# A graph network on one core: gating two pairs ahead in the third stage, and adding the edge bias on VectorE in the first two

**Profiler page.** The page is one execution under the profiler, slowest core; times in us unless marked ns, Lnnn a source line. Parts: engine busy times, 40 slices in busy tenths (PEclk is TensorE's granted clock), DMA queues, the critical chain, the costliest instruction groups (busy, mean ns, idle before and its releaser), DMA issues. The chain is left out here.

```text
span 1653.2 us, 31051 instructions
## 1 busy us (share of the span) xinstructions
PE 1246.2 (75%) x7674; PEld 937.3 (57%) x7675; DVE 931.5 (56%) x2251; ACT 500.2 (30%) x1106; POOL 1027.0 (62%) x1068
## 2 busy tenths in 40 slices
PE   3591299998888865399989998657777777777774
PEld 2490277776667754277777776445444444444443
DVE  8898466665556544344444443844555555555557
ACT  2770033333333220133333333042222222222221
POOL 6277777777777067777777777127555555655620
PEclk9795599999999976699999999968999999999997
DMA  7634388887777243488888887035565555666631
GB/s 199 188 100 113 92 238 246 253 243 220 227 222 230 75 99 95 128 248 234 236 240 239 234 244 221 26 122 163 164 170 163 168 165 164 168 164 165 167 84 63
DMA packets 243637, 288.36 MB, mean 174 GB/s; under 512 B 77978, under 2 KB 216967, under 8 KB 242831
## 3 DMA queue, kind: packets, MB, share of 16 engines
q1 hardware_dynamic: 187017, 177.16, 33.8%
q0 software_dynamic: 43648, 105.59, 26.1%
q10 hardware_dynamic: 12906, 4.81, 1.4%
HBM read 212.99 MB, written 74.79 MB: 174 GB/s over the span
## 5 line engine op out<-in xcount | busy, mean ns | idle before, releaser
L1717 POOL DMA_INDIRECT ring<-node_dram,tile_src x314 | 296.5, 944 | 250.9 <-DVE work L1814 132.1
L1500 PE MATMUL bank<-ring,work 128*128 x1408 | 385.9, 399 | 43.7 <-issue 24.2
L255 POOL DMA_INDIRECT ring<-atable_dram,tile_src x314 | 312.0, 993 | 125.9 <-issue 89.6
L255 POOL DMA_INDIRECT ring<-btable_dram,tile_src x314 | 303.8, 967 | 99.1 <-issue 91.7
L1500 PEld LDWEIGHTS bank<-ring,work 128*128 128x128 f32 x1408 | 244.1, 192 | 108.4 <-issue 85.4
L1436 ACT ACTIVATE work<-bank 128x384 f32<-128x384 f32 x313 | 153.5, 490 | 436.3 <-PE bank L1479 431.9
L1523 DVE TENSOR_TENSOR nodes<-bank,nodes 128x260 f32 (+1 forms) x352 | 149.3, 424 | 230.6 <-PE bank L1500 228.6
L1820 DVE TENSOR_TENSOR work<-bank,ring 128x512 f32<-128x512 f32 x157 | 108.5, 691 | 225.0 <-PE bank L1770 198.1
L1781 PE MATMUL bank<-ring,work 128*128 x704 | 195.1, 404 | 42.4 <-ACT ring L1733 42.4
L1478 PE MATMUL bank<-w_edge_comb,work 128*128 128x256 f32 x626 | 188.8, 382 | 0.0
L1781 PEld LDWEIGHTS bank<-ring,work 128*128 128x128 f32 x704 | 121.8, 190 | 115.5 <-issue 105.1
(11 more groups left out here) (236 smaller groups left out, 1527.6 us busy)
## 6 DMA issues: line engine op xcount, KB each, us to landing
ring<-parts_dram SPq DMA_DIRECT2D x157, 384.0 KB, 3.5
parts_dram<-work SPq DMA_DIRECT2D x156, 384.0 KB
x_nodes<-in_edge_attr_dram SPq DMA_DIRECT2D x40, 256.0 KB
hot<-in_edge_attr_dram SPq DMA_DIRECT2D x38, 256.0 KB
x_nodes<-in_edge_attr_dram SPq DMA_DIRECT2D x40, 128.0 KB
ring<-atable_dram,tile_src POOLq DMA_INDIRECT x314, 3.6
ring<-btable_dram,tile_src POOLq DMA_INDIRECT x314, 3.5
ring<-node_dram,tile_src POOLq DMA_INDIRECT x314
```

The lines of the kernel that those rows point to most:

```text
L255: pool.indirect_dma_start(self.ring[:, t % (2 * RING), :], None, table_dram, bass.IndirectOffsetOnAxis(ap=k.tile_src[:, t:t + 1], axis=0)) ...
L1500: last = pe.matmul(ps[b], onehot[:, s % MSGS, n, :], pair[:, n * cols:(n + 1) * cols], start=n == 0, stop=n == 1)
L1717: pool.indirect_dma_start(node[:, q % HELD, n, :], None, table_dram, bass.IndirectOffsetOnAxis(ap=k.tile_src[:, t:t + 1], axis=0)).then_in ...
```

**Timings so far.**

| what | before |
| --- | --- |
| time, median of 3 runs | 1652.9 us (1649.13 to 1653.45) |
| the profiled execution's own time, and its span | 1654.9 us, 1653.2 us |
| TensorE busy | 1246.2 us (75%) |
| VectorE busy | 931.5 us (56%) |
| ScalarE busy | 500.2 us (30%) |
| GpSimd busy | 1027.0 us (62%) |
| granted TensorE clock, 1340 to 1600 us (third stage) | 1.00 of full speed |
| DMA share and rate, 780 to 1040 us (second stage) | 0.81, 232 GB/s |
| DMA share and rate, 1340 to 1600 us (third stage) | 0.59, 160 GB/s |

**Computes.**

```python
# attention layer, twice (4 heads, then 1)
h = (x @ W).reshape(-1, heads, ch)
out = segment_sum(alpha[:, :, None] * h[src], dst, num_segments=N)
...
# edge network
node_proj = node_h @ W_node + b_node
m1 = node_proj[src] * (dist @ W_dist + b_dist)      # dist: 40000 x 64
m2 = edge_h @ W_edge + b_edge                       # edge_h: 40000 x 128
m = jnp.tanh(jnp.concatenate([m1, m2], axis=1) @ W_comb)
h = jax.ops.segment_sum(m, dst, num_segments=N)
h = h / jnp.linalg.norm(h, axis=1, keepdims=True)
```

**Change tried.** In the first two stages the bias matmul is dropped, its bias becomes a row in all 128 partitions (384 wide, the last 128 zeros, as the other bias is inside its own product), and the copy of the products out of PSUM moves from ScalarE to VectorE as one addition of that row, one step after the products. VectorE does it after the step's one-hot (and, in the first stage, the scaling of the rows) and before its add to the nodes. The small chain that split the bias into three bf16 rows at the start goes. In the third stage the gated tile has four buffers instead of two, and VectorE gates pair v+2 where it gated pair v+1. The diff is cut to its core.

```diff
--- before.py
+++ after.py
@@ -220,8 +220,8 @@
     k.w_edge_comb = k.sb("w_edge_comb", [DE, D])
     k.w_comb1 = k.sb("w_comb1", [HID, D])
     k.w_dist = k.sb("w_dist_ext", [DC + 1, HID])
-    k.bias3 = k.sb("bias3", [DC + 1, D], BF16)
-    k.ones3 = k.sb("ones3", [DC + 1, P], BF16)
+
+    k.bias = k.sb("bias_row", [P, D + HID])
 
 
     k.ring = k.sb("ring", [P, 2 * RING * ROW])
@@ -701,8 +701,6 @@
     wet = room.take(HID, [DE])
     wc2 = room.take(HID, [D])
     be = room.take(HID, [1])
-    rest = room.take(DC + 1, [D])
-    part = room.take(DC + 1, [D], BF16)
     pt, pw, pb = k.bank[4][:, 0:DE], k.bank[5][:, 0:D], k.bank[5][:, D:2 * D]
     preset = k.sem("w_preset")
     w1_in = k.sem("w1_in")
@@ -761,8 +759,6 @@
         dve.memset(k.x[:, NT - 1, :], 0.0).then_inc(preset, 1)
         dve.memset(k.w1[:, :, C:H * (C + 1):C + 1], 0.0)
         dve.memset(k.w2[:, :, D:D + 1], 0.0)
-        link(dve.memset(k.bias3[:, :], 0.0))
-        dve.memset(k.ones3[:, :], 1.0)
 
     def fold_first(dve):
         link = links[0]
@@ -782,7 +778,7 @@
         pe.transpose(pt, we, k.ident[:, :]).then_inc(turned, 1)
         pe.wait_ge(turned_out, 1)
         pe.matmul(pw, wet, wc2, start=True, stop=True)
-        pe.matmul(pb[0:DC + 1, :], bcast(be, [[0, DC + 1]]), wc2, start=True, stop=True).then_inc(folded, 1)
+        pe.matmul(pb, bcast(be, [[0, P]]), wc2, start=True, stop=True).then_inc(folded, 1)
 
     def fold_vector(dve):
         link = links[0]
@@ -796,13 +792,8 @@
         dve.wait_ge(folded, 1)
         dve.tensor_copy(k.w_edge_comb[:, :], pw)
 
-        link(dve.tensor_copy(rest, pb[0:DC + 1, :]))
-        link(dve.tensor_copy(k.bias3[0:1, :], rest[0:1, :]))
-        for n in range(2):
-            link(dve.tensor_copy(part, rest))
-            link(dve.tensor_tensor(rest, rest, part, ALU.subtract))
-            row = 32 * (n + 1)
-            link(dve.tensor_copy(k.bias3[row:row + 1, :], rest[row:row + 1, :]))
+        dve.tensor_copy(k.bias[:, 0:D], pb)
+        dve.memset(k.bias[:, D:D + HID], 0.0)
 
     return fold_first, other_weights, fold_tensor, fold_vector
 
@@ -1427,23 +1418,13 @@
             at_least(act, parts_made, u - 1)
             act.activation(attrs_t[:, j % 2, :, 0:TE], ps_t[j % 2][:, :, 0:TE], ACT.Copy).then_inc(turned_out, 1)
 
-        def copy_parts(u, j, it):
-            act.wait_ge(parts_made, u + 1)
-            slot = j // PAIR % 2
-            if j % PAIR == 0:
-
-                at_least(act, parts_out[slot], 16 * (2 * it + j // GROUP))
-            act.activation(parts[:, slot, j % PAIR, :], ps_p[j % 2], ACT.Copy).then_inc(parts_ready, 1)
-
         def body(it):
             for j in range(PER_ITER):
                 copy_turned(PER_ITER * it + j, j)
-                copy_parts(PER_ITER * it + j, j, it)
 
         rolled(act, iters, body)
         if has_last:
             copy_turned(PER_ITER * iters, 0)
-            copy_parts(PER_ITER * iters, 0, iters)
 
     @block.gpsimd
     def _(pool):
@@ -1474,8 +1455,7 @@
             pe.wait_ge(turned_out, u + 1)
             at_least(pe, parts_ready, u - 1)
             ea_t, ed_t = attrs_t[:, j % 2, 0, :], attrs_t[0:DC + 1, j % 2, 1, :]
-            pe.matmul(ps_p[j % 2][:, 0:D], k.ones3[:, :], k.bias3[:, :], start=True, stop=False)
-            pe.matmul(ps_p[j % 2][:, 0:D], ea_t, k.w_edge_comb[:, :], start=False, stop=True)
+            pe.matmul(ps_p[j % 2][:, 0:D], ea_t, k.w_edge_comb[:, :], start=True, stop=True)
             pe.matmul(ps_p[j % 2][:, D:D + HID], ed_t, k.w_dist[:, :], start=True, stop=True
                       ).then_inc(parts_made, 1)
 
@@ -1522,6 +1502,13 @@
             to = acc[:, at, :].rearrange("p a c -> p (a c)")
             dve.tensor_tensor(to, ps[b], to, ALU.add).then_inc(added, 1)
 
+        def add_bias(u, j, it):
+            dve.wait_ge(parts_made, u + 1)
+            slot = j // PAIR % 2
+            if j % PAIR == 0:
+                at_least(dve, parts_out[slot], 16 * (2 * it + j // GROUP))
+            dve.tensor_tensor(parts[:, slot, j % PAIR, :], ps_p[j % 2], k.bias[:, :], ALU.add).then_inc(parts_ready, 1)
+
         def body(it, batch):
             before = step_list(dve, regs, k.node_tile_before, it, NT)
             for s in range(TURN):
@@ -1545,6 +1532,8 @@
                         last = dve.tensor_scalar(onehot[:, m, n, :], k.iota_n[0:TE, :], dst[:, n:n + 1],
                                                  weights[:, n:n + 1], ALU.is_equal, ALU.mult)
                     last.then_inc(onehot_ready, 1)
+                if (not isinstance(v, int) or v > 0) and still(v - 1, tiles):
+                    add_bias(v - 1, (s - 1) % TURN, it)
                 if not isinstance(v, int) or v >= SUM_LAG:
                     add(v - SUM_LAG, (s - SUM_LAG) % SUMS, bass.ds(before[s], 1))
                 if first_tile > 0 and isinstance(v, int) and v >= STEPS - TURN:
@@ -1644,6 +1633,8 @@
     acc = k.nodes[:, :, 0:D]
 
     HELD = TURN
+
+    GATED = 4
     SUMS = 4
     MSGS = 4
     THIRDS = MSG_RING // TURN
@@ -1658,7 +1649,7 @@
         node = room.take(TE, [HELD, 2, HID])
         parts = room.take(P, [HELD, 2, D + HID])
         msg = room.take(TE, [MSG_RING, 2 * D])
-        gated = small.take(TE, [2, 2, HID])
+        gated = small.take(TE, [GATED, 2, HID])
         gated_t = small.take(HID, [2, 2, TE])
         z = small.take(TE, [2, 2 * D])
         onehot = small.take(TE, [MSGS, 2, P])
@@ -1760,7 +1751,7 @@
 
                 at_least(pe, turned_out, v - 1)
                 for n in range(2):
-                    last = pe.transpose(ps_t[s % 2][:, n, :], gated[:, s % 2, n, :], k.ident[0:TE, 0:TE])
+                    last = pe.transpose(ps_t[s % 2][:, n, :], gated[:, s % GATED, n, :], k.ident[0:TE, 0:TE])
                 last.then_inc(turned, 1)
 
             def combine(v, s):
@@ -1810,8 +1801,8 @@
                 r = s % HELD
                 dve.wait_ge(node_in[r], 32 * it + 32)
                 dve.wait_ge(parts_in[r], 16 * it + 16)
-                at_least(dve, turned, v - 1)
-                dve.tensor_tensor(gated[:, s % 2, :, :], node[:, r, :, :], parts[0:TE, r, :, D:D + HID],
+                at_least(dve, turned, v + 1 - GATED)
+                dve.tensor_tensor(gated[:, s % GATED, :, :], node[:, r, :, :], parts[0:TE, r, :, D:D + HID],
                                   ALU.mult).then_inc(gated_ready, 1)
 
             def add_part(v, s):
@@ -1838,8 +1829,8 @@
                 before = step_list(dve, regs, k.node_tile_before, it, NT)
                 for s in range(TURN):
                     v = TURN * it + s
-                    if still(v + 1, PAIRS):
-                        gate(v + 1, s + 1, it + (s + 1) // TURN)
+                    if still(v + 2, PAIRS):
+                        gate(v + 2, s + 2, it + (s + 2) // TURN)
                     if still(v, PAIRS):
                         add_part(v, s)
                     place(v, s)
@@ -1848,6 +1839,7 @@
 
             link(dve.memset(acc[:, :, 0:HID], 0.0))
             gate(0, 0, 0)
+            gate(1, 1, 0)
             rolled_turns(dve, body)
             before = step_list(dve, regs[0:SUM_LAG], k.node_tile_before, STEPS // LIST, NT)
             for v in range(STEPS - SUM_LAG, STEPS):
```

**Forecast.** It took a loop through VectorE to bound the third stage and GpSimd's gathers the first two: 157 pairs x (3.17 - 2.58) = 93 us saved, almost nothing in the early stages, giving 1561 us, between 1545 and 1587 us.

**After the run.** The kernel now needs 4.3% less time.

| | before | after |
| --- | --- | --- |
| time, median | 1652.09 us (4 runs, 1649.13 to 1653.45) | 1580.68 us (4 runs, 1580.44 to 1582.91) |
| ratio after / before, 95% interval | | 0.9573 (0.9556 to 0.959) |
| span of the profiled execution | 1653.2 us | 1578.7 us |
| TensorE, VectorE, ScalarE busy | 1246.2, 931.5, 500.2 us | 1191.3, 1072.4, 376.9 us |
| start to the first add of the second stage | 691.6 us | 695.8 us |

The time fell by 71 us. The last three rows cut the two spans at VectorE's adds to the nodes: the last part gave 97.7 us, and the parts ahead of it took back 4.2 + 19.0 = 23.2 us. Of the 4.2 us, 0.8 lie ahead of the first add of the first stage (200.3 and 201.1 us).

A forecast was written before the change was run, and what follows sets the result against it.

The forecast's parts named there:

- The third stage: Third-stage pair loop: gating two pairs ahead removes TensorE's 0.43 us wait, 3.17 to 2.58 us a pair, 93 us saved.
- 2.66 less some tenth: TensorE's third-stage pair: 1.53 us from turn to scatter plus the scatter, some tenth less where the next turn overlaps.
- a floor of 2.49 us a pair: GpSimd in the third stage: gathers of 0.94 us plus 0.30 us of issue each, 2.49 us for a pair.
- The first stage: First stage: GpSimd's gathers set the pace; VectorE's added work fits its 68.7 us idle, gaining almost nothing.
- The work of one addition: VectorE in the first two stages: about 0.5 us more per step, estimated from its adds of PSUM.
- The second stage: Second stage: GpSimd's 185 gathers, 175.4 + 53.6 us in 230 us, set the pace, so almost nothing is gained.
- The way to the other side: Both early stages: VectorE and its waits become the limit, 165 us lost, about 1725 us; slower by over 0.3%: 0.03.

**Why the prediction was right in direction and 20 us too low.**

The prediction was 1561 us: 93 us saved in the third stage and nothing in the first two. The kernel took 1580.68 us. The main cause of the measured gain is that VectorE gates two pairs ahead in the third stage: with that part alone the kernel took 1552.07 us against 1649.96, 97.9 us less. The change in the first two stages took 28.6 us of it back (1580.68 less 1552.07), some 20 of it in the second stage.

**The third stage: right, and nearly the right size.** The step was that TensorE idles 0.43 us in each pair for VectorE's gate, that gating two ahead removes this, and that the tanh and the scatter then set 2.58 us a pair. The pair went from 3.17 to 2.57 us with reloads. That the size fits so well is in part luck: most pairs take 2.44 us, where the sum had 2.66 less some tenth, and the reload of the lists, for which the sum had only a little, makes up for it (one pair in eight takes 3.22 us). From the first to the last scatter the stage went from 510.2 to 415.7 us, 94.5 us, and the fill from the second stage's last add to the first scatter went from 56.9 to 53.8 us. What TensorE still waits for is ScalarE's tanh, 40.2 us between 1150 and 1540 us, as before (38.2 us). GpSimd, which I took for a floor of 2.49 us a pair, needs 2.52 (281.7 + 90.0 us for 295 gathers) and waited 5.2 us in that stretch for the gate, against 132.1 us before, so it is close behind:

```profile
L1708 POOL DMA_INDIRECT ring<-node_dram,tile_src x295 | 281.7, 955 | 90.0 <-issue 84.8 <-DVE work L1805 5.2
L1772 PE MATMUL bank<-ring,work 128*128 x611 | 172.1, 404 | 40.2 <-ACT ring L1724 40.2
```

That the order and not the four buffers brought it was run: with four buffers and the gate one pair ahead the kernel took 1654.14 us, with two buffers and the gate two ahead 1550.85 us.

**The first stage: right.** The step was that gathers set its pace and that VectorE's added work fits in its idle time. The gathers set it from about 350 us on, and with that its end: before, VectorE's scaling of the rows waited 1.9 us for landed rows between 200 and 350 us and 68.7 between 350 and 550. The last gather started at 537.7 us before and at 538.1 after. First to last add took 368.0 us before (200.3 to 568.3) and 368.9 after (201.1 to 570.0). VectorE's idle time for landed rows fell from these 68.7 us to this, over the steady part of the stage (350 to 550 us, of the list of waits after):

```profile
DVE ring L1527 <- POOLq L249: 30.6, 49, 1.3
```

The work of one addition was estimated at 0.5 us and measured at 0.554. The Trainium skill, "VectorE: DVE Perf Modes", section on the trn2 errata, gives an fp32 `tensor_tensor` add of N elements as (N+151)/0.96 ns; for 384 columns that is an estimate of 557 ns. This case's trace agrees: 554 ns is the mean of its 313 additions, which read one operand from PSUM.

**The second stage: this step failed.** It said that GpSimd's gathers set the pace there too, so that neither the matmul and the copy that go nor the addition that comes would count. GpSimd was indeed busy without a gap, but hardly anyone waited for it: in 230 us TensorE had waited 5.4 us for landed rows. The prediction read the pace from GpSimd's own row (175.4 + 53.6 us in 230), and for this stage from no row of who waited for it. The pace was nearly TensorE's own work: it was busy for 209.1 of these 230 us. The runs show that gathers were not the limit: with the bias added two steps late, the last gather started at 1041.8 us, 3 us later than before, but the stage took 353.4 us from first to last add instead of the 373.3 of before. There it ended 6 us behind the last gather instead of 26, so gathers come next as a limit.

What the change did there was to close a loop. VectorE, in order, waits for the products of the last step, adds the bias, adds to the nodes and only then builds the one-hot of the step after next. TensorE waits for that one-hot and only then loads the step's gather count into a register, about 0.3 us in most steps and 0.8 us or more in some, before it scatters. The loop spans two steps. Without the addition it was estimated from the trace at 4.2 us; with 0.55 us more that is 4.75, or 2.37 us a step. Measured were 97 steps in 230 us, 2.37 us each, against 2.24 before, while TensorE's busy time in them fell from 209.1 to 193.7 us. The stage went from 373.3 to 392.3 us. Each link was cut in turn:

| kernel | second stage, first to last add | time |
| --- | --- | --- |
| kernel before, with the third stage's part of the change alone (ScalarE copies) | 372.5 us | 1552.07 us |
| the same, and VectorE waits for the products of the step before, without work | 370.6 us | 1557.01 us |
| whole change | 392.3 us | 1580.68 us |
| whole change, count loaded before the wait for the one-hot | 351.9 us | 1543.64 us |
| whole change, bias added two steps late | 353.4 us | 1540.78 us |

In this stage the wait without the work cost nothing (the 5 us more in that kernel's time lie ahead of it), and the work cost nothing either where the wait or the late load was gone. All three in one loop cost about 40 us, of which the matmul and the copy that go give back 20. The loss is therefore not VectorE's throughput. As it was made, the change in the first two stages loses 28.6 us; with the bias added two steps late it gains 11.3 (1540.78 against 1552.07 us).

**The way to the other side** was named as VectorE and its waits becoming the limit of both early stages, 165 us. A loop through VectorE did become the limit, in one of them, at 19 us. In the first stage, where VectorE also scales the rows, the added work cost no time (368.0 and 368.9 us). There are 313 additions, not some 330. Pricing them as the addition's length times the steps was the wrong sum: a loop costs only what it is longer than the pace that is there.

**What to carry to other kernels.**

A busy engine bounds a stage only if somebody waits for it: before writing off what happens on the others, read who ended the idle time of the engines that use its work (68.7 us of waiting for rows in the first stage, 5.4 in the second, with gathers as busy in both). The distance from its last piece of work to the end of the stage does not tell by itself: the first stage, whose end the gathers did set, ended 30.6 us behind its last gather, as 19 of its 176 steps need no new rows, and the second 26 us behind. When work moves to an in-order engine, price the loop and not the work: list what that engine does behind the new wait, what the other side does behind that, and divide by the steps the loop spans; one more step of lag, or a register load hoisted over the wait, can turn a loss into a gain (here from 1580.68 to 1540.78 and 1543.64 us, where the kernel without the added work took 1552.07). To free an engine from a wait, issue the producer's work a round earlier first, and add buffers only if the trace shows it waiting for room.

**What the runs showed of the hardware that was not expected.**

Register loads in a queue take time in sequence with the waits around them. On TensorE's queue a load of one register took 297 ns at least and up to 1175, of eight registers 592 to 599. After, 800 to 1030 us:

```profile
L1474 PEldq TENSOR_LOAD <-need x98: 297/315/1175, 799.8 to 1029.3; - x98
```

```profile
L688 DVEq TENSOR_LOAD <-node_tile_before x13: 597/706/939, 800.9 to 1027.1; - x13
L688 PEldq TENSOR_LOAD <-slot x13: 592/595/599, 801.6 to 1028.0; - x13
```

The Trainium skill, "DMA: Bandwidth & Descriptors", section on latency and other measured facts, puts the floor of a `tensor_load` at about 600 ns. The loads of eight registers on TensorE's queue come to that (592 to 599 ns), but the load of one falls below it, and here the measured 297 ns decides.

Such a load counts as busy on no engine. It shows only as a gap before the matmul, here put down to GpSimd's report of landed rows: 15.8 us of such gaps fell to 2.3 when the load was moved ahead of the wait for the one-hot. What made single loads take 0.8 us and more is open.
